# Probability-value products in four column groups that give the attention output transposed, with the inverse sums transposed and spread

**Profiler page.** One profiled execution on the slowest core, in us unless ns is written; L12 is line 12 of the kernel. 1 busy time (PEld: TensorE's weight loads), 2 busy tenths in 40 slices (PEclk: granted clock), 3 DMA queues, 4 the chain that ended last, 5 costly groups with the idle time before them and its releaser, 6 DMA issues.

```text
span 107.6 us, 2111 instructions
## 1 busy us (share of the span) xinstructions
PE 99.0 (92%) x655; PEld 78.9 (73%) x655; DVE 74.5 (69%) x188; ACT 67.2 (62%) x145; POOL 71.9 (67%) x119
## 2 busy tenths in 40 slices
PE   5979999999999999999997999999989999999910
PEld 2246898676887768787775799978867887899900
DVE  1094937868999999879657868084654694489881
ACT  5016456489959849593946665827474627785870
POOL 7700999999599999889873050508895344699820
PEclk9999999999999999999999999999999999999996
DMA  3899996000000000000000000000000000000334
GB/s 89 269 286 363 421 321 241 37 6 0 3 3 0 9 0 0 0 0 0 6 0 0 0 6 0 0 0 0 0 9 0 0 0 0 0 9 0 133 114 144
DMA packets 3755, 6.64 MB, mean 62 GB/s; under 512 B 1312, under 2 KB 2592, under 8 KB 3488
## 3 DMA queue, kind: packets, MB, share of 16 engines
q1 hardware_dynamic: 3600, 6.30, 17.2%
q10 hardware_dynamic: 144, 0.20, 0.7%
HBM read 5.45 MB, written 1.05 MB: 60 GB/s over the span
## 4 chain that ended last, share of the span: by engine, by line
PE 72%; ACT 6%; POOL 6%; DMA 4%; DVE 4%; issue 4%; POOLq 0%; DVEq 0%; ACTq 0%
PE bank L1011 11%; PE bank L918 8%; PE bank L995 7%; PE twins L1057 6%; PE twins L984 6%; PE twins L1068 6%; PE bank L1037 5%; PE bank L929 5%; PE bank L1068 5%; DMA xT_mem<-xT_dram 4%; PE bank L1057 4%; PE twins L981 3%; PE twins L892 2%; PE bank L958 2%; POOL hid_lo L406 1%
## 5 line engine op out<-in xcount | busy, mean ns | idle before, releaser
L289 DVE SCALAR_TENSOR_TENSOR sh<-twins,early,pr 128x512 f32<-128x512 f32 (+1 forms) x12 | 9.0, 750 | 11.2 <-ACT pr L518 11.0
L1011 PE MATMUL bank<-vblk,prT 128*128 128x34 f32 x128 | 15.8, 268 | 0.0
L1011 PEld LDWEIGHTS bank<-vblk,prT 128*128 128x128 f32 x128 | 15.6, 192 | 0.2
L518 ACT ACTIVATE pr<-twins,early 128x512 f32<-128x512 f32 (+1 forms) x12 | 8.2, 686 | 9.5 <-PE twins L1068 9.5
L406 POOL TENSOR_TENSOR hid_lo<-sh,hid_hi 128x512 fp32r<-128x512 f32 x7 | 9.0, 1297 | 6.1 <-ACT hid_hi L524 5.9
L775 DVE TENSOR_REDUCE nmax<-twins 128x8 f32<-128x512 f32 x16 | 10.9, 684 | 2.8 <-PE twins L984 2.8
L1057 PE MATMUL twins<-xT_hi,gu_hi 128*128 128x512 f32 x44 | 12.6, 405 | 0.0
L1068 PE MATMUL twins<-xT_lo,gu_hi 128*128 128x512 f32 x44 | 12.0, 391 | 0.0
L585 ACT ACTIVATE prT<-bank 128x512 f32<-128x512 f32 x16 | 9.5, 595 | 3.9 <-PE bank L995 3.9
L609 ACT ACTIVATE pr<-sh 128x512 f32<-128x512 f32 x16 | 10.1, 629 | 2.8 <-DVE sh L779 2.7
L779 DVE TENSOR_TENSOR sh<-twins,nmax 128x512 f32<-128x512 f32 x16 | 11.1, 692 | 0.5
(11 more groups left out here) (140 smaller groups left out, 248.3 us busy)
## 6 DMA issues: line engine op xcount, KB each, us to landing
ffn_mem<-gu_dram SPq DMA_DIRECT2D x1, 1408.0 KB, 7.9
xT_mem<-xT_dram SPq DMA_DIRECT2D x2, 512.0 KB, 4.6
xT_mem<-x_dram SPq DMA_DIRECT2D x1, 1024.0 KB, 7.5
out_dram<-ffn_mem SPq DMA_DIRECT2D x8, 128.0 KB, 1.7
ffn_mem<-dw_dram SPq DMA_DIRECT2D x1, 768.0 KB, 8.9
wqkv<-wqkv_dram SPq DMA_DIRECT2D x1, 384.0 KB, 3.7
wo<-wo_dram SPq DMA_DIRECT2D x1, 256.0 KB, 5.2
early<-early_dram ACTq DMA_DIRECT2D x1, 199.0 KB, 2.4
```

What stands on the lines that cost most here:

```text
L1011: last = mm(pv_bank[:, at:at + 2 * (HD + 1)], prT[:, k % 3, j, :], vblk[:, g // NT, kv, :, :], start=True, stop=True)
```

**Starting point.**

- time, median of 3: 109.11 us
- profiled execution: 109.39 us, its span 107.6 us
- TensorE busy: 99.0 us (92%)
- TensorE weight loads: 78.9 us (73%)
- VectorE busy: 74.5 us (69%)
- ScalarE busy: 67.2 us (62%)
- GpSimd busy: 71.9 us (67%)
- share of TensorE in the chain that ended last: 72%
- granted TensorE clock: 0.99

**Computes.**

```python
imp = (gelu(x @ W1 + b1) @ W2 + b2)[..., 0]
idx = sort(top_k(imp, 64))
k, v = split(x[idx] @ Wkv)               # 4 heads of 16
q, k = rope(x @ Wq), rope(k, idx)        # 16 heads of 16
scores = where(idx > position, -1e9, q @ k.T / 4)
attn = softmax(scores) * sigmoid(imp[idx])
x = layernorm(x + (attn @ v) @ Wo)
x = layernorm(x + ((silu(x @ gate_w.T * gate_s) * (x @ up_w.T * up_s)) @ down_w.T) * down_s)
```

**Patch.**

- `weigh`: the values (`vblk`, 32 columns for two heads) are the weights, and the transposed probabilities stream. Four pairs of heads write four groups of 32 output partitions. Sums come from products with a new block of zeros and ones (`dblk`, 32 columns), accumulated over the two steps of a tile, in the same four groups.
- ScalarE copies outputs and sums (`pvS`, 128x384) in place of the transposed output (128x256).
- The sums are transposed by TensorE (`sums_T`), inverted by VectorE (`inverse`), repeated 16 times each by ScalarE (`expand`, 128x256), and transposed twice by TensorE (`spread`). VectorE multiplies (`normalize`) and writes `oT`, which the projection reads.
- The steps at which stages run are given in lists. Six units of the feed-forward part are within the steps, as before. The values of the second sequence and the first normalisation on GpSimd change places, sums of low parts and the flag move by some steps.

```diff
-        vblk = sb("vblk", [P, NB, KVH, 2, HD + 1])
+        vblk = sb("vblk", [P, NB, KVH, 2, HD])
+        dblk = sb("dblk", [P, 2, 2 * HD])
...
-        QT_AT, NORM_LAG, OT_LAG, WO_LAG, LN_LAG = -2, 4, 5, 6, 6
+        QT_AT, TAKE_LAG = -2, 4
+        DENT_AT = [5, 7, 9, 11, 13, 15, 17, 18]
+        EXPAND_AT = [6, 8, 10, 12, 14, 16, 17, 18]
+        R_AT = [7, 9, 11, 13, 15, 16, 17, 18]
+        MUL_AT = [7, 9, 11, 13, 15, 16, 17, 19]
+        PROJECT_AT = [8, 10, 12, 14, 16, 17, 18, 19]
...
-        X1T_AT = [10, 12, 14, 15, 16, 18, 20, 22]
+        X1T_AT = [11, 12, 14, 15, 18, 19, 20, 21]
...
-        SUMS_AT, FLAG_AT, FLAG_READ = [6, 7, 8, 9, 11, 12], 13, 14
+        SUMS_AT, FLAG_AT, FLAG_READ = [7, 8, 9, 11, 13, 15], 16, 17
...
+            def expand(g):
+                act.wait_ge(s_rden, g + 1)
...
+                act.activation(rexp[g % 2].rearrange("p (h d) -> p h d", h=H),
+                               rden[:, g % 2, :].unsqueeze(2).to_broadcast([P, H, HD]), ACT.Copy).then_inc(s_rexp, 1)
...
-                    act.activation(oT[:, g % 2, :, :], oT_bank[:, 0:D].rearrange("p (c t) -> p c t", c=DC),
-                                   ACT.Copy).then_inc(s_oT, 1)
+                    act.activation(pvS[g % 2], pv_bank[:, 0:D + P], ACT.Copy).then_inc(s_pvS, 1)
...
+            def inverse(g):
...
+                v.reciprocal(rden[:, g % 2, :].rearrange("p (h q j) -> p q h j", h=2, q=PAIRS),
+                             sums.rearrange("p q (h j) -> p q h j", h=2)).then_inc(s_rden, 1)
...
             def normalize(g):
-                v.reciprocal(rden[:, g % 2, :], pv[:, :, HD]).then_inc(s_rden, 1)
-                dve.wait_ge(s_rden, g + 1)
-                v.tensor_tensor(o[:, g % 2, :].rearrange("p (h d) -> p h d", h=H), pv[:, :, 0:HD],
-                                rden[:, g % 2, :].unsqueeze(2).to_broadcast([P, H, HD]), ALU.mult).then_inc(s_o, 1)
+                dve.wait_ge(s_Rp, g + 1)
+                dve.wait_ge(s_pvS, g + 1)
...
+                v.tensor_tensor(oT[:, g % 2, :, :].rearrange("p c t -> p (c t)"), pvS[g % 2][:, 0:D], R_place(g), ALU.mult).then_inc(s_oT, 1)
...
-                    pe.wait_ge(s_o, g)
-                for j in range(PAIRS):
-                    last = mm(pv_bank[:, at:at + 2 * (HD + 1)], prT[:, k % 3, j, :], vblk[:, g // NT, kv, :, :],
-                              start=True, stop=True)
+                    pe.wait_ge(s_pvS, g)
...
+                def values_of():
+                    for j in range(PAIRS):
+                        kv = 2 * (half * PAIRS + j) // (H // KVH)
+                        last = mm(pv_bank[j * 2 * HD:(j + 1) * 2 * HD, half * P:(half + 1) * P], vblk[:, g // NT, kv, :, :],
+                                  prT[:, k % 3, j, :], start=True, stop=True)
+                    return last
+                def sums_of():
+                    for j in range(PAIRS):
+                        last = mm(pv_bank[j * 2 * HD:(j + 1) * 2 * HD, D:D + P], dblk[:, half, :],
+                                  prT[:, k % 3, j, :], start=half == 0, stop=half == 1)
+                    return last
...
-            def o_T(g):
...
-                two_transposes(oT_bank, o[:, g % 2, :], s_oTp)
+            def sums_T(g):
+                pe.wait_ge(s_pvS, g + 1)
...
+                nc.tensor.transpose(denT_place(), pvS[g % 2][:, D:D + P], ident).then_inc(s_denTp, 1)
+            def spread(g):
+                pe.wait_ge(s_rexp, g + 1)
...
+                for c in range(DC):
+                    last = nc.tensor.transpose(R_place(g)[:, c * P:(c + 1) * P], rexp[g % 2][:, c * P:(c + 1) * P], ident)
+                last.then_inc(s_Rp, 1)
```

More of the change, by code:

```diff
@@ L157, in layer_kernel @@
         oT = sb("oT", [P, 2, DC, P])
+        pvS = [order[:, n * (D + P):(n + 1) * (D + P)] for n in range(2)]
+        rexp = [o[:, n, :] for n in range(2)]
         Y1_BUFS = 3
@@ L188, in layer_kernel @@
             qkv qraw qc qs qr qTp qT selp sel kc ks krep kT kblk vblk maskT
-            scores nmax sh pr prTp prT pv rden o oTp oT wo y1 st1 mv1 ve1 rs1 nm1 x1 x1Tp x1T x1lo
+            scores nmax sh pr prTp prT pv pvS denTp rden rexp Rp oT wo y1 st1 mv1 ve1 rs1 nm1 x1 x1Tp x1T x1lo
             gup sil hidf hhi hlo hlo_dve down z2 y2 y2_pool st2 mv2 sd2 rs2 nm2 x2 x2_last stored""".split()
@@ L193, in layer_kernel @@
          s_gate, s_qkv, s_qraw, s_qc, s_qs, s_qr, s_qTp, s_qT, s_selp, s_sel, s_kc, s_ks, s_krep, s_kT,
-         s_kblk, s_vblk, s_maskT, s_scores, s_nmax, s_sh, s_pr, s_prTp, s_prT, s_pv, s_rden, s_o,
-         s_oTp, s_oT, s_wo, s_y1, s_st1, s_mv1, s_ve1, s_rs1, s_nm1, s_x1, s_x1Tp, s_x1T, s_x1lo, s_gup, s_sil,
+         s_kblk, s_vblk, s_maskT, s_scores, s_nmax, s_sh, s_pr, s_prTp, s_prT, s_pv, s_pvS, s_denTp, s_rden, s_rexp, s_Rp,
+         s_oT, s_wo, s_y1, s_st1, s_mv1, s_ve1, s_rs1, s_nm1, s_x1, s_x1Tp, s_x1T, s_x1lo, s_gup, s_sil,
          s_hidf, s_hhi, s_hlo, s_hlo_dve, s_down, s_z2, s_y2, s_y2_pool, s_st2, s_mv2, s_sd2, s_rs2, s_nm2, s_x2, s_x2_last, s_stored) = (s[n] for n in names)
@@ L230, in layer_kernel @@
         PT_LAG, PV_LAG = 2, 3
-        QT_AT, NORM_LAG, OT_LAG, WO_LAG, LN_LAG = -2, 4, 5, 6, 6
-        GU_AT = NHT + 1
+        QT_AT, TAKE_LAG = -2, 4
[4 more added lines that the diff above has]
+        PROJECT_AT = [8, 10, 12, 14, 16, 17, 18, 19]
+        DRAIN = GU_AT = NHT + 1
+        BEHIND_UNIT = 18
         KEYS_AT = 6
-        X1T_AT = [10, 12, 14, 15, 16, 18, 20, 22]
-        STEPS = X1T_AT[-1] + 1
+        X1T_AT = [11, 12, 14, 15, 18, 19, 20, 21]
+        STEPS = GU_AT + NI
         SUMS = GU_PIECES + DW_PIECES
-        SUMS_AT, FLAG_AT, FLAG_READ = [6, 7, 8, 9, 11, 12], 13, 14
+        SUMS_AT, FLAG_AT, FLAG_READ = [7, 8, 9, 11, 13, 15], 16, 17
         def tile_at(step, lag):
@@ L241, in tile_at, with denT_place, R_place @@
             return g if not odd and 0 <= g < G else None
+        def denT_place():
+            return sel_bank[:, 0:P]
+        def R_place(g):
+            return twins[1][:, D:2 * D] if g < G - 1 else oT_bank[:, 0:D]
         def x1T_at(step):
@@ L307, in values @@
             for j in range(2):
-                ops.tensor_scalar(vblk[:, b, :, j, 0:HD], v4, gate_sel[:, b:b + 1], halfm[:, j:j + 1], ALU.mult, ALU.mult).then_inc(s_vblk, 1)
+                ops.tensor_scalar(vblk[:, b, :, j, :], v4, gate_sel[:, b:b + 1], halfm[:, j:j + 1], ALU.mult, ALU.mult).then_inc(s_vblk, 1)
         def mask(engine, ops, b):
@@ L458, in _ @@
                     gu_low(3)
-                    norm1(0)
+            values(pool, nc.gpsimd, 1)
+            norm1(0)
             for g in range(1, G):
@@ L463, in _ @@
                         hid_low(n)
-                if g == 1:
-                    values(pool, nc.gpsimd, 1)
                 norm1(g)
@@ L573, in _, with take_x1T @@
             take_qT(1)
+            def expand(g):
+                act.wait_ge(s_rden, g + 1)
+                if g >= 2:
+                    act.wait_ge(s_Rp, g - 1)
+                act.activation(rexp[g % 2].rearrange("p (h d) -> p h d", h=H),
+                               rden[:, g % 2, :].unsqueeze(2).to_broadcast([P, H, HD]), ACT.Copy).then_inc(s_rexp, 1)
+            def take_x1T(g):
+                act.wait_ge(s_x1Tp, g + 1)
+                act.activation(xT_hi[:, :, tok(g)], sel_bank[:, 0:D].rearrange("p (c t) -> p c t", c=DC),
+                               ACT.Copy).then_inc(s_x1T, 1)
             for step in range(STEPS):
@@ L576, in _ @@
                     take_qkv(G - 1)
+                if step in EXPAND_AT and step < DRAIN:
+                    expand(EXPAND_AT.index(step))
                 g = tile_at(step, QT_AT)
@@ L586, in _ @@
                                    ACT.Copy).then_inc(s_prT, 1)
-                g = tile_at(step, OT_LAG)
+                g = tile_at(step, TAKE_LAG)
                 if g is not None:
-                    act.wait_ge(s_oTp, g + 1)
+                    act.wait_ge(s_pv, 2 * g + 2)
+                    if g == 0:
+                        act.wait_ge(s_rank, NT * NB)
                     if g >= 2:
-                        act.wait_ge(s_wo, g - 1)
-                    act.activation(oT[:, g % 2, :, :], oT_bank[:, 0:D].rearrange("p (c t) -> p c t", c=DC),
-                                   ACT.Copy).then_inc(s_oT, 1)
+                        act.wait_ge(s_oT, g - 1)
+                    act.activation(pvS[g % 2], pv_bank[:, 0:D + P], ACT.Copy).then_inc(s_pvS, 1)
+                if step in EXPAND_AT and step >= DRAIN:
+                    expand(EXPAND_AT.index(step))
                 if step < GU_PIECES:
@@ L613, in _ @@
                     take_imp(1)
[L614 to L618, removed]
+                if x1T_at(step) is not None and step < BEHIND_UNIT:
+                    take_x1T(x1T_at(step))
                 if step == NHT - 1 + PT_LAG:
@@ L622, in _ @@
                     unit(step - GU_AT)
+                if x1T_at(step) is not None and step >= BEHIND_UNIT:
```

(146 more changed lines are left out.)

**Forecast.** The prediction took TensorE to bound the kernel where the change acts: 4.0 us saved on products, less 1.2 for transposes and 1.0 where VectorE is full, gives 1.8 us, so 109.1 becomes 107.3 us, between 104.9 and 111.0.

**Effect.** Slower: a run takes 1.5% more time than it did.

The changed kernel takes 110.68 us (median of 4 runs, 110.62 to 110.79) beside 109.03 us before: ratio 1.0149, 95% interval 1.0122 to 1.0176. It is 1.6 us slower. The profiled execution took 110.66 us, its span is 108.9 us.

What follows compares the result with a forecast made beforehand.

Steps and rivals of the forecast that it cites:

- TensorE sets the pace: Where the change acts, TensorE was taken as the limit: busy 4.98 of 5.00 us from 40 to 45 and 50 to 55 us.
- Four column groups overlap, the products of a step cost 0.56 us instead of 0.81: In each of 16 attention steps, sixteen overlapping passes replace eight on TensorE, saving 0.25 us a step, 4.0 us in all.
- the 0.07 us added for filling: In a step's products on TensorE, an allowance on top of 0.49 us for four overlapping groups, giving 0.56 us.
- One more transpose for each tile, 1.2 us: On TensorE, an added transpose for each of eight tiles costs about 0.15 us with its switch, 1.2 us in all.
- 1.0 us off where VectorE is full: In the first four or so steps VectorE is full, so TensorE's 0.25 us a step is not gained there.
- the longer chain of a tile: Milder way to slower: in-order TensorE would wait in a tile's copy-to-product chain; no size given, slower outcomes together had chance 0.26.
- The strongest way to slower: Short passes and sixteen weight loads overlap only twofold, 0.98 us a step, 113.0 us in all; slower outcomes together had chance 0.26.

**Why the prediction was wrong.**

It forecast 107.3 us, 1.8 us faster; the time was 110.68 us, 1.6 us slower than before (ratio 1.0149, interval 1.0122 to 1.0176).

The main cause: the change puts the transposed sums of each tile into the PSUM bank that key selection, the flag and the transposed x1 also use, and TensorE, which runs its list in order, has to wait there for VectorE. With the sums of seven of the eight tiles in another bank, and the waits that guard them moved along, the kernel took 108.28 us, 2.4 us less and faster than before (ratio 0.9948, interval 0.9927 to 0.9968). One wait, 1.53 us ahead of key selection, is two thirds of it: with only the first tile's sums moved the time was 109.10 us.

Step by step:

- *TensorE sets the pace.* True before the change, where it waited 0.9 us in all between 28 and 80 us. But that it has no slack was read as if the others had plenty. With the sums in the other bank TensorE was busy 97.2 us and the time was 108.28 us; with the whole chain of sums left out TensorE was busy 94.6 us and the time was 108.27 us. By then it waited for GpSimd and VectorE, 2.6 us for GpSimd's normalised tiles alone.
- *Four column groups overlap, the products of a step cost 0.56 us instead of 0.81.* Right. The trace shows 0.57 us for sixteen passes. That the 0.07 us added for filling fitted is luck, since no row stood behind it. At 0.12 us for a pass of 128 columns alone sixteen would take 1.96 us, so the overlap is 3.4-fold. In its table of packed products the Trainium skill ("TensorE: Matmul & The Clock Gate", section "Measured speedup vs the span model") has 2.38 times for three column tiles of 512 columns; the trace here agrees in kind, with 3.4 times for four tiles of 128 columns.
- *One more transpose for each tile, 1.2 us.* Measured 0.21 us each, 1.7 us in all. Products and transposes together: 16 x 0.24 - 1.7 = 2.2 us less, against 2.8 us forecast. TensorE's busy time fell by 2.3 us (99.0 to 96.7), but 1.1 us of that lies ahead of the first scores, where the work is the same. Behind them it fell by 1.1 us: as the sum says up to the scores of step 15 (0.5 us up to step 5, 0.1 us to step 6, 1.3 us to step 15, without the moved projection), and behind these, where 0.3 us less was due, it rose by 0.75 us. Ends of passes are modelled in the profile, so a part of each stand may show as busy; no run settles it.
- *1.0 us off where VectorE is full.* This stood for all waiting, and it was put in the first four or so steps. Nothing was lost there: from the scores of step 0 to those of step 5 the kernel gained 0.49 us, twice 0.24, as two steps' products lie in between. From the scores of step 6 to those of step 15 it gained 1.3 us. It lost 1.4 us at key selection, between the two, and 1.7 us at the end of attention.
- *The failed step.* The prediction named the longer chain of a tile (copy, transpose, inverse, spread, transpose, product), in which TensorE would wait, "a milder one" among the ways to slower, and put it at nothing in the sum. It should have been a term of it: TensorE's waits between 28 and 80 us add up to 3.55 us, against 0.89 us before. The longest could be read from the changed kernel: key selection waits for the first inversion, and that inversion is behind reductions and subtractions of 0.69 us each in VectorE's list. Not all of the 3.55 us is the bank's: 0.66 us is a wait for GpSimd, and the 0.77 us at the flag did not go with the sums in another bank, where 0.73 us stood at the same step.
- *What the bank does not explain.* Without its waits the kernel is 0.7 us faster than before, not 1.8 us. The smaller gain in work (2.2 us and not 2.8 us) and the waits that are left (1.7 us against 0.9 us before) go that way; how they share it is not shown.
- *The strongest way to slower*, a merely twofold overlap at 113.0 us, did not come about.

The waits on the shared bank cannot simply be dropped. The Trainium skill ("PSUM — Partial Sum Buffer", section "PSUM bank collisions raise a hardware error") says that TensorE may not write a bank while another engine uses the same partitions of it. No run here provoked that; the experiments moved the data instead.

Two other outcomes show how little room GpSimd's order of work leaves. With the sums in the other bank and the flag back at its old steps the kernel took 117.99 us, and ScalarE waited up to 6.2 us for GpSimd's low parts of the down weights. And with the chain left out and every step as before it took 110.17 us, with ScalarE waiting up to 3.6 us for the same operation. What stays open is how much below 108.3 us a kernel with this chain could come if GpSimd's work were reordered; that was not tried.

**What to carry to other kernels.**

When a cheaper operation needs a longer chain across engines, price the chain where it meets an engine that runs in order: for each new wait, ask what stands ahead of the awaited operation in the other engine's list. A buffer shared with another stage turns such a chain into a wait of that stage, so choose the place by who writes there next, not by who has columns free. And a bottleneck that is 92% busy may hide waits for the others, though none of them is over 70% busy: here 2.6 us less of TensorE's work (97.2 to 94.6 us) left the time where it was (108.28 and 108.27 us).

**What the runs showed of the hardware.**

Four groups of 32 output partitions ran together 3.4-fold for f32 products of 128 columns with new weights for every pass: sixteen passes in 0.57 us, 36 ns each, where one alone takes 0.12 us. The weight loads did not stand in the way. Timeline of the changed kernel, the weight loads of the same step as above:

```profile
43.68 0.16 PEld L1062 LDWEIGHTS bank<-prT,vblk 128*32 128x32 f32 x8 [0.17 <-issue]
...
43.82 0.24 PEld L1068 LDWEIGHTS bank<-prT,dblk 128*32 128x32 f32 x8
```

Eight loads of 32 columns took 0.16 us together, though each is 0.11 us long.

The granted clock fell while TensorE stood for 2.9 us (50.57 to 53.49 us, in the kernel with the sums in the other bank and the flag at its old steps). It was 1.00 up to 52.00 us, 0.70 in the mean from there to 53.49 us, and 0.50 from 53.49 to 58 us: the lower level, 1.2 instead of 2.4 GHz. The four projection passes at 53.49 us took 2.05 us instead of 1.10 us. Over the stretch from 35 to 60 us the clock is 0.86, where the changed kernel has 1.00:

```profile
35.00:60.00 25.00, 21.41 (x216) 13.97 (x216) 14.28 (x33) 14.11 (x34) 17.88 (x27) 0.86 0.00 1
```
